# Scores and thresholds of a graph kernel in three bands of columns, with the turned blocks spread between them

**Trace summary.** The page is one execution under the profiler, slowest core; times in us unless marked ns, Lnnn a source line. Parts: engine busy times, 40 slices in busy tenths (PEclk is TensorE's granted clock), DMA queues, the critical chain, the costliest instruction groups (busy, mean ns, idle before and its releaser), DMA issues.

```text
span 828.1 us, 13672 instructions
## 1 busy us (share of the span) xinstructions
PE 801.5 (97%) x5024; PEld 447.9 (54%) x5027; DVE 743.9 (90%) x1186; ACT 529.3 (64%) x865; POOL 87.6 (11%) x175
## 2 busy tenths in 40 slices
PE   2999999989999999999999999999999999999997
PEld 0444474545555555555555555555555555555553
DVE  6999877998998989898989898989898989898986
ACT  3888757986666656565656565656565656565650
POOL 3777571002000000000000000000000000000000
PEclk9999989999999999999999999999999999999999
DMA  8999930022214141414141414141414141414012
GB/s 335 420 420 420 428 161 1 2 77 102 103 52 153 51 153 52 153 53 153 51 153 52 153 52 153 52 153 51 154 51 154 52 153 51 153 52 154 26 77 102
DMA packets 29105, 110.52 MB, mean 133 GB/s; under 512 B 2920, under 2 KB 3056, under 8 KB 28016
## 3 DMA queue, kind: packets, MB, share of 16 engines
q1 hardware_dynamic: 28896, 109.66, 34.9%
q10 hardware_dynamic: 144, 0.00, 0.0%
HBM read 76.09 MB, written 33.56 MB: 132 GB/s over the span
## 4 chain that ended last, share of the span: by engine, by line
PE 91%; ACT 3%; DVE 3%; issue 2%; DMA 1%; POOL 0%; SPq 0%; DVEq 0%; ACTq 0%; POOLq 0%
PE ps L1561 60%; PE ps L1417 10%; PE ps L1594 8%; PE ps L1534 3%; PE ps L1535 3%; PE ps L1536 3%; PE ps L1482 1%; DMA x_most<-in_x_dram 1%; ACT edges_t L756 1%; ACT weights L744 1%; PE ps L1502 1%; ACT adj_t L737 0%; DVE result L1245 0%; DVE adj L975 0%; ACT squares L763 0%
## 5 line engine op out<-in xcount | busy, mean ns | idle before, releaser
L1561 PE MATMUL ps<-right,left 128*128 128x512 f16 x2328 | 518.5, 379 | 2.6 <-ACT u L725 0.7
L1561 PEld LDWEIGHTS ps<-right,left 128*128 128x128 f16 x2328 | 226.6, 98 | 258.3 <-ACT u L725 1.5
L697 ACT CAST left<-z 128x512 f16<-128x512 f32 x202 | 120.1, 617 | 136.2 <-DVE z L1087 67.5
L1130 DVE TENSOR_TENSOR left<-z,left 128x512 f16<-128x512 f32 x202 | 132.0, 685 | 0.9 <-ACT left L697 0.7
L652 ACT ACTIVATE h<-x,norms 128x1024 f32<-128x1024 f32 x62 | 76.8, 1239 | 44.9 <-DVE h_lo L1094 36.7
L1534 PE MATMUL ps<-w_hi,h_hi 128*128 128x128 f16 x496 | 86.3, 219 | 0.0
L1417 PE MATMUL ps<-x_most,ident 128*128 128x512 f32 x166 | 74.9, 613 | 11.7 <-ACT x_most L614 11.7
L1536 PE MATMUL ps<-w_hi,h_lo 128*128 128x128 f16 x496 | 86.3, 219 | 0.0
L1535 PE MATMUL ps<-w_lo,h_hi 128*128 128x128 f16 x496 | 86.3, 219 | 0.0
L1245 DVE SCALAR_TENSOR_TENSOR result<-result,bias_sb,x 128x1024 f32<-128x1024 f32 (+1 forms) x65 | 83.8, 1291 | 0.2
L818 ACT ACTIVATE z<-ps,dinv_y 128x128 f32<-128x128 f32 x240 | 65.1, 382 | 22.7 <-PE ps L1536 22.7
(11 more groups left out here) (179 smaller groups left out, 864.8 us busy)
## 6 DMA issues: line engine op xcount, KB each, us to landing
x<-in_x_dram SPq DMA_DIRECT2D x64, 512.0 KB, 5.2
out_dram<-result SPq DMA_DIRECT2D x63, 512.0 KB, 3.1
x_most<-in_x_dram SPq DMA_DIRECT2D x27, 1024.0 KB, 18.0
x_most<-in_L_gnn_gumbel_dram SPq DMA_DIRECT2D x8, 1024.0 KB, 20.9
x_end<-in_x_dram SPq DMA_DIRECT2D x4, 1024.0 KB, 19.0
x_most<-in_x_dram SPq DMA_DIRECT2D x2, 256.0 KB, 3.0
x_most<-in_x_dram SPq DMA_DIRECT2D x1, 512.0 KB, 6.1
dinv_row<-dinv_dram SPq DMA_DIRECT2D x1, 512.0 KB, 4.6
```

Of the source, the lines that this page charges most:

```text
L697: act.copy(left[:, parity, k, 0], z[:, place_in_z(p, of)]).then_inc(left_hi_ready, 1)
L1130: dve.tensor_tensor(left[:, parity, k, 1], z[:, place_in_z(p, LEFT[k])], left[:, parity, k, 0], ALU.subtract).then_inc(left_lo_ready, 1)
L1561: mm = pe.matmul(bank(BANK[k]), left[:, p % 2, k, left_part, i * P:i * P + P], right[:, right_half, i, RIGHT[k]], start=(k in OPENS and n ...
```

**Starting point.**

- time, median of 3 runs: 829.02 us (828.65 to 829.21)
- profiled execution, its own time: 829.9 us
- span in its trace: 828.1 us
- mean granted TensorE clock: 0.996
- PE / DVE / ACT / POOL busy: 801.5 / 743.9 / 529.3 / 87.6 us
- chain that ended last: PE 91%, ACT 3%, DVE 3%, issue 2%

**Task.**

```python
sim = (x_norm @ x_norm.T + 1.0) * 0.5
sim_flat = sim.reshape(-1)
score0 = sim_flat + gumbel[:, 0]
score1 = 1.0 - sim_flat + gumbel[:, 1]
adj = (score0 > score1).astype(xp.dtype).reshape(n, n)
adj_sym = jnp.clip(adj + adj.T, 0.0, 1.0)
nmask = jnp.clip(adj_sym + jnp.eye(n, dtype=xp.dtype), 0.0, 1.0)
common = nmask @ nmask.T
max_common = common.max()
valid = adj_sym * (common > 1.0).astype(xp.dtype) > 0
struct = jnp.where(valid, common / max_common * common, 0.0)
W = adj * struct
deg = W.sum(axis=0)
dinv = jnp.where(deg > 0, deg ** (-0.5), 0.0)
Wn = dinv[:, None] * W * dinv[None, :]
xw = jnp.einsum('nbt,to->nbo', xp, weight)
out = jnp.einsum('sd,sbt->dbt', Wn, xw) + bias
```

**Change tried.** The columns of scores and thresholds are cut in three bands of 512, 256 and 256 instead of two of 512, which makes 24 units of 16. The first four turns follow units 9, 11, 13 and 15, the next two units 19 and 21, and two remain behind the last unit; the PSUM slots of the turned blocks follow that order. The masks of the first two row blocks come behind thresholds 19 and 21, and each mask waits on the thresholds of its whole row block. On GpSimd, `low_h(3, 1)` comes behind the eight diagonals.

```diff
--- before.py
+++ after.py
@@ -219,7 +219,8 @@
 
             return BANK_2 if odd_of_couple(p) else bank(BANK_B)
 
-        UNITS = 2 * S
+        BANDS = (slice(0, H), slice(H, H + 2 * P), slice(H + 2 * P, N))
+        UNITS = len(BANDS) * S
 
         def even_of_couple(p):
 
@@ -252,7 +253,9 @@
         def first_slot(p):
 
             return p % 2
-        TURN_SLOT = (2, 3, 2, 3, 1, 2, 3, 1)
+        TURN_SLOT = (2, 3, 2, 3, 2, 3, 1, 2)
+        TURN_BAND = (0, 0, 0, 0, 1, 1, 2, 2)
+        TURN_BEHIND = {2 * S - 7: 0, 2 * S - 5: 1, 2 * S - 3: 2, 2 * S - 1: 3, 3 * S - 5: 4, 3 * S - 3: 5}
 
         def turns_kept(t):
 
@@ -586,12 +589,12 @@
                 pool.tensor_tensor(h_lo[:, parity], h[:], h_hi[:, parity], ALU.subtract).then_inc(h_lo_ready, 1)
 
             low_h(2, 0)
-            low_h(3, 1)
             for s in range(S):
                 node = slice(s * P, s * P + P)
                 pool.wait_ge(nmask_offdiag, s + 1)
                 pool.affine_select(out=nmask[:, s, node], in_=nmask[:, s, node], compare_op=ALU.not_equal, fill=1.0, base=0,
                                    pattern=[[-1, P]], channel_multiplier=1).then_inc(nmask_ready, 1)
+            low_h(3, 1)
 
             for b in range(4, FIRST_LOW):
                 low_h(b, b % 2)
@@ -969,21 +972,22 @@
 
             def threshold(n):
 
-                half, s = n // S, n % S
+                band, s = BANDS[n // S], n % S
                 dve.wait_ge(noise_ready, s + 1)
                 dve.wait_ge(sim_done, n + 1)
-                dve.tensor_tensor(adj[:, s, HALVES[half]], bank(n % 4), noise[:, s, HALVES[half]],
+                dve.tensor_tensor(adj[:, s, band], bank(n % 4)[:, 0:band.stop - band.start], noise[:, s, band],
                                   ALU.is_gt).then_inc(adj_ready, 1)
 
             def mask(s):
 
+                dve.wait_ge(adj_ready, 2 * S + s + 1)
                 dve.wait_ge(adj_t_ready, s + 1)
                 dve.tensor_tensor(nmask[:, s], adj[:, s], adj_t[:, s], ALU.max).then_inc(nmask_offdiag, 1)
 
             for n in range(UNITS):
                 threshold(n)
-                if n in (12, 14):
-                    mask(n // 2 - 6)
+                if n in (2 * S + 3, 2 * S + 5):
+                    mask(n // 2 - S - 1)
             for s in range(2, S):
                 mask(s)
 
@@ -1466,10 +1470,7 @@
 
             def transpose_edges(t):
 
-                if t < KS:
-                    pe.wait_ge(adj_ready, S)
-                else:
-                    pe.wait_ge(adj_ready, UNITS)
+                pe.wait_ge(adj_ready, (TURN_BAND[t] + 1) * S)
                 if TURN_SLOT[t] in TURN_SLOT[:t]:
                     pe.wait_ge(adj_t_ready, turns_kept(t))
                 for d in range(S):
@@ -1478,8 +1479,9 @@
                 mm.then_inc(sym_done, 1)
 
             def similar(n, left_, right_, opens=False, closes=False):
-                half, s = HALVES[n // S], n % S
-                return pe.matmul(bank(n % 4), left_[:, s * P:s * P + P], right_[:, half], start=opens, stop=closes)
+                band, s = BANDS[n // S], n % S
+                return pe.matmul(bank(n % 4)[:, 0:band.stop - band.start], left_[:, s * P:s * P + P], right_[:, band],
+                                 start=opens, stop=closes)
 
             pe.wait_ge(feats_hi_ready, 1)
             for n in range(4):
@@ -1494,8 +1496,8 @@
                     similar(n, feats_hi, feats_hi, opens=True)
                 similar(n, feats_hi, feats_lo)
                 similar(n, feats_lo, feats_hi, closes=True).then_inc(sim_done, 1)
-                if n >= 9 and n % 2:
-                    transpose_edges(n // 2 - 4)
+                if n in TURN_BEHIND:
+                    transpose_edges(TURN_BEHIND[n])
 
             def common_step(s, c):
                 for half in HALVES:
@@ -1512,11 +1514,9 @@
                                    skip_group_check=True)
                 mm.then_inc(inside_done, 1)
 
-            transpose_edges(4)
-            transpose_edges(5)
+            transpose_edges(6)
+            transpose_edges(7)
             for c in range(S):
-                if c + 6 < S:
-                    transpose_edges(c + 6)
                 pe.wait_ge(nmask_ready, c + 1)
                 common_step(0, c)
```

**Outcome.** New time over old: 1.0020, so close to no change.

| | before | after |
|---|---|---|
| time, median of 20 runs | 828.65 us (827.40 to 829.77) | 830.07 us (829.30 to 831.81) |
| ratio | | 1.0020, 95% interval 1.0014 to 1.0027 |
| span of the trace on record | 828.1 us | 829.6 us |
| busy PE / DVE / ACT / POOL | 801.5 / 743.9 / 529.3 / 87.6 us | 801.0 / 744.1 / 529.5 / 88.9 us |

A forecast was written before the change was run, and what follows sets the result against it. No engine alone was the limit, but a chain through the last turned block, its ScalarE copy, VectorE's last mask and GpSimd's diagonal; a last mask 0 to 0.5 us earlier gave about 0.3 us gained: 828.7 us, range 827.6 to 830.2 us.

The forecast's parts named there:

- a last mask that comes 0 to 0.5 us earlier: On VectorE, ahead of the first block of common counts: the last mask was to end 0 to 0.5 us earlier.
- The tail: After the last scores: two turns (0.46 us each) and most copies (1.02 us each) leave; VectorE replaces ScalarE as its limit.
- the layout in time: Forecast schedule: last threshold about 127.0 us, two turns by 128.0 us, two copies by 129.8 us, masks to 130.5 to 131.0 us.
- a last mask at 130.97 us: VectorE in the kernel before: end of the last mask, taken as today's level, with four copies running from 126.48 us.
- thresholds of the first band end at 118.2 us as now: VectorE, first column band: its thresholds were to end at 118.2 us, unchanged from the kernel before.
- Half-width scores: TensorE's 256-column score matmuls: about 0.12 us each against 0.23 us full, so two bands cost almost what one did.
- the strongest way to slower: TensorE's f32 scores: weight loads don't overlap short matmuls, 48 cost 0.07 us more each, 3.4 us, giving 831.5 us; slower: 0.08.
- A 256-column threshold: VectorE: one threshold over 256 columns estimated at 0.42 us, from 0.69 us for 512 columns and 1.23 us for 1024.
- all thresholds together: VectorE: 24 thresholds for 16, 8 x 0.69 + 16 x 0.42 = 12.2 us against 11.0 us, 1.2 us more.
- a later mask moves the end of the kernel one for one: After the last mask: a ScalarE chain follows, so an earlier or later last mask moves the kernel's end equally.
- The moved low part of h: GpSimd: the low part of h that the change moves is not needed until long after; no time given.
- VectorE's last six masks: VectorE: six remaining masks of 0.60 to 0.68 us each, running from 127.0 us to 130.5 to 131.0 us.

**Why the prediction was wrong.**

It said 828.7 us, 0.3 us less than before, from a last mask that comes 0 to 0.5 us earlier. The kernel became 1.4 us slower, 0.2%. That 830.07 us still lies in the stated range of 827.6 to 830.2 us is due to the width of the range.

**The main cause.** The change put more scores and turns behind a point that TensorE may not pass before 120.5 us, the start of turn 2; from there to the last common counts it takes 10.62 us instead of 9.51 us, 1.11 us of the 1.4 us. Turn 2 of `adj` may not start before ScalarE has copied turn 0 out of the same PSUM slot. ScalarE's queue has, ahead of the copies, h and its high part of batch 3; these wait until GpSimd has made the low part of h of batch 2, and GpSimd gets to that only when the noise is done, at 114.9 us. So the first copy starts at 119.4 us and turn 2 at 120.5 us, whether TensorE was ready 0.93 us or 2.18 us before. This gate was there before as well, at 120.15 us in a second trace of the kernel before. What the change did was to put work behind it. Turn 2 came after 14 of 16 full-width units, and now comes after 14 of 24, with the last ten of half width: from the gate on, ahead of the last threshold, stand ten half-width units of 0.35 us instead of two full ones of 0.69 us, and four turns (2 to 5) instead of one (turn 2). So TensorE ends its last scores 5.77 us behind the gate instead of 2.06 us, in second traces of both kernels:

```profile
121.81 0.40 PE L1482 MATMUL ps<-feats_hi,feats_lo 128*128 128x512 f32 x1
```

```profile
126.01 0.28 PE L1483 MATMUL ps<-feats_hi,feats_lo 128*128 128x256 f32 x1
```

The last threshold comes 6.38 us behind the gate instead of 4.11 us, 2.27 us more. That is less than on TensorE, because in the kernel before VectorE ends its last threshold 2.05 us behind the last scores, with two masks among its last thresholds, one of them of 1.81 us instead of 0.68 us; in the changed kernel it is 0.61 us behind. The tail, from the last threshold to the last steps of the first block of common counts, gives back 1.16 us (4.24 us instead of 5.40 us): 1.11 us slower. With batch 3 put behind the copies on ScalarE the changed kernel took 828.37 us instead of 830.09 us, and the kernel before with the same move (and the low part of h of batch 3 behind the diagonals, as in the changed kernel) took 828.30 us: without the gate, no cost and no gain of the three bands can be seen.

**The rest, 0.3 us.** The pause at the gate is 0.93 us in one trace of the changed kernel and 2.18 us in another, and behind the longer one the granted clock fell from 1.00 (2.4 GHz) to 0.50 (1.2 GHz) from about 121.6 to 125.0 us. That trace has a span of 829.6 us and the other 828.0 us. Between 115 and 121 us TensorE was busy for 1.50, 1.38 and 0.44 us of each 2 us in the trace with the fall, and for 1.85, 2.00 and 1.07 us in the other. Nine of 31 runs took 830.78 us or more, at a median of 831.35 us; the others have a median of 829.79 us, 1.14 us above the kernel before, near the 1.11 us of the traces. That the nine are the runs with the fall is not shown, as only one of them has a trace. When eight idle matmuls filled 0.9 us of the pause, no time was above 830.42 us, and six of 11 runs had a mean granted clock of 0.999 or more, where none of the 31 had more than 0.997. So the fall goes with the pause, and filling it did away with the fall; what in the pause lets the clock fall is not shown. The two second traces also differ by 0.37 us ahead of the gate, where GpSimd ends the noise at 114.94 us instead of 114.57 us, and that stays open. The Trainium skill, "TensorE: Matmul & The Clock Gate", Part 1, says that an idle TensorE drops to half rate and that the place of the change varies from run to run. The two traces of the changed kernel fit this, with 0.50 behind the wait of 2.18 us and 1.00 behind that of 0.93 us.

**The step that failed: no wait of turn 2 in the layout in time, and the level it was compared with.** The layout started from thresholds of the first band that end at 118.2 us and let every turn follow its scores at once; the wait of turn 2 for the copy of turn 0 was put at nothing. Measured, that wait is 0.93 and 2.18 us. The times that the layout gave are nearly right even so: it forecast the last threshold at 127.0 us and two turns done by 128.0 us, and the second trace of the changed kernel has 126.90 us and 128.0 us. This is luck. There turn 0, which needs the whole first band, starts at 116.97 us, over a microsecond before the forecast, and the wait takes that back: from 118.2 us, two turns of 0.46 us and four half-width units of 0.35 us would have brought turn 2 to 120.5 us (an estimate), just where the gate opens. And it compared with a last mask at 130.97 us, from a trace in which the clock was 0.50 during the first scores, so that TensorE reached turn 0 only at 118.58 us and the gate cost nothing. That execution took 829.9 us, which stood in the table beside a median of 829.02 us. In a second trace of that kernel, of 828.39 us, the last two steps of the first block of common counts started at 129.66 us instead of 131.17 us. The common execution of the kernel before was 1.3 us better than the one that was read (828.65 against 829.9 us), and the changed kernel gets nothing from an early turn 0, since the gate holds it. The forecast "thresholds of the first band end at 118.2 us as now" took an accident of one execution for a property of the kernel.

**A row that was there.** The timeline of the kernel before, in the trace that was read, already showed the gate, unused: ScalarE waiting 5.13 us for the low part of h of batch 2, and the first copy right behind the high part.

```profile
117.09 1.24 ACT L652 ACTIVATE h<-x,norms 128x1024 f32<-128x1024 f32 x1 [5.13 <-POOL h_lo L586]
118.37 1.05 ACT L656 CAST h_hi<-h 128x1024 f16<-128x1024 f32 x1
118.58 0.62 PE L1476 MATMUL ps<-ident_bf,adj 128*128 128x128 bf16 x8
...
119.32 1.00 ACT L737 CAST adj_t<-ps 128x1024 bf16<-128x1024 f32 x1
```

The copy has no idle time in front of it in this row, where the next two have 0.8 to 0.9 us each: ScalarE came from the high part straight to it. The turn was done at 119.20 us, so here the gate cost only about 0.1 us, and an earlier turn would have gained nothing.

**What was right.** Half-width scores cost 0.12 us each, forecast and measured, so the strongest way to slower that was named, weight loads that don't overlap the short matmuls (priced at 3.4 us and given as 831.5 us, though 3.4 us on top of 828.7 us make 832.1 us), did not happen. A 256-column threshold takes 0.422 us alone, forecast 0.42 us, and in a row of four 0.375 us each, so all thresholds together took 11.3 us against 11.0 us, and not the forecast 12.2 us. That a later mask moves the end of the kernel one for one is borne out: the last steps of the first block of common counts start 1.48 us later in the second traces, and the spans differ by 1.5 us. The moved low part of h made no difference: put back, 830.26 us beside 830.09 us. The tail became shorter, 5.40 to 4.24 us, and VectorE's last six masks run without a pause from 126.86 to 130.93 us, as forecast (127.0 us to 130.5 to 131.0 us); but they share the limit with the diagonals on GpSimd, next.

**The diagonals.** The prediction gave no time to any diagonal. With VectorE's masks back to back, the chain goes through them (second trace of the changed kernel: chain, then all diagonals with the shortest, median and longest in ns, then one mask):

```profile
127.70 0.52 POOL nmask L595
128.22 0.08 issue
128.30 0.61 POOL nmask L595
...
130.38 0.71 POOL nmask L595
```

```profile
L595 POOL TENSOR_SCALAR_AFFINE_SELECT nmask<-nmask x8: 292/655/702, 125.1 to 131.1; 128x128 bf16<-128x128 bf16 x8
```

```profile
129.47 0.77 DVE L985 TENSOR_TENSOR nmask<-adj,adj_t 128x1024 bf16<-128x1024 bf16 x1
```

A diagonal takes 0.29 us while a threshold runs, and 0.61 to 0.70 us while masks run. The masks suffer too: 0.77 us instead of 0.68 us, one every 0.70 us instead of every 0.61 us. The Trainium skill, "SBUF — State Buffer", section "Who interferes with whom", says that a VectorE instruction with two SBUF inputs contends with a GpSimd instruction that reads SBUF. The mask has two such inputs, and the trace agrees with 0.61 to 0.70 us against 0.29 us.

**What to carry to other kernels.**

When work is moved earlier, look for what holds the first consumer, not only for the data: a copy in an in-order queue can sit behind an unrelated operation that waits for a third engine, and what is put behind that gate can no longer use the time ahead of it. Compare the profiled execution's own time with the median before its times are taken as the level; where they differ, find out which stretch differs and whether the changed kernel would gain by it too. A stretch at half the clock can hide a wait that other executions have.

**What the runs showed of the hardware.**

The same kernel made its first scores at different clocks from one execution to the next: the kernel before at 0.50 from 109 to 115 us in one trace and at 1.00 in another, the changed kernel at 1.00 in one and at 0.50 in part in another (windows of TensorE, 111 to 113 us, first the kernel before, then its second trace):

```profile
111.00:113.00 2.00, 2.00 (x6) 0.50 0.30 121
```

```profile
111.00:113.00 2.00, 2.00 (x10) 1.00 0.29 119
```

In the second trace of the kernel before a mask on VectorE took 1.81 us instead of 0.68 us, beside the low part of h on GpSimd, which ran from 119.17 to 121.30 us:

```profile
119.17 2.13 POOL L586 TENSOR_TENSOR h_lo<-h,h_hi 128x1024 f16<-128x1024 f32 x1 [2.50 <-ACT h_hi L656]
120.04 1.81 DVE L981 TENSOR_TENSOR nmask<-adj,adj_t 128x1024 bf16<-128x1024 bf16 x1 [0.60 <-ACT adj_t L737]
```

That mask is the first; it ended at 121.85 us, 0.55 us behind the low part of h, and the mask behind it took 0.68 us.
